# Gates on GpSimd from a copy by ScalarE, final states copied by fours, B loads ahead of C loads, sums three slots behind the scans

**Profiler page.** The page is one execution under the profiler, slowest core; times in us unless marked ns, Lnnn a source line. Parts: engine busy times, 40 slices in busy tenths (PEclk is TensorE's granted clock), DMA queues, the critical chain, the costliest instruction groups (busy, mean ns, idle before and its releaser), DMA issues.

```text
span 17496.0 us, 198937 instructions
## 1 busy us (share of the span) xinstructions
PE 15152.8 (87%) x33842; PEld 5676.7 (32%) x33842; DVE 16748.0 (96%) x18597; ACT 12367.2 (71%) x16724; POOL 13684.8 (78%) x14673
## 2 busy tenths in 40 slices
PE   1776889999988989889888988899989998999888
PEld 0332333333333333333333333333333333333333
DVE  8887999999999999999999999999999999999999
ACT  0112777777777777777777777777777777777776
POOL 0001888888888888888888888888888888888887
PEclk9898888889888888998988899898898889888898
DMA  4333888888888888888888888888888888888887
GB/s 174 111 116 121 293 291 293 288 295 293 290 292 289 291 288 296 291 294 291 293 291 290 292 291 295 289 293 291 294 291 291 291 290 295 292 292 289 291 293 262
DMA packets 1353751, 4807.98 MB, mean 275 GB/s; under 512 B 157016, under 2 KB 157536, under 8 KB 1337312
## 3 DMA queue, kind: packets, MB, share of 16 engines
q1 hardware_dynamic: 1317856, 4673.21, 78.7%
q0 software_dynamic: 35840, 134.23, 3.0%
HBM read 4571.69 MB, written 167.77 MB: 271 GB/s over the span
## 4 chain that ended last, share of the span: by engine, by line
PE 26%; DVE 22%; issue 20%; POOL 16%; ACT 14%; DMA 1%; DVEq 1%; POOLq 0%; ACTq 0%; SPq 0%
POOL arena L419 13%; DVE arena L1123 12%; PE PS L877 12%; ACT arena L657 5%; DVE arena L1075 4%; PE PS L799 2%; PE PS L772 2%; PE PS L874 2%; DVE PS L1114 2%; ACT xn L559 1%; PE PS L847 1%; POOL rlu L425 1%; PE PS L854 1%; ACT vab L569 1%; PE PS L807 1%
## 5 line engine op out<-in xcount | busy, mean ns | idle before, releaser
L419 POOL TENSOR_TENSOR arena<-arena 128x512 f32<-128x512 f32 x8192 | 10550.8, 1292 | 1045.5 <-DVE arena L1123 996.6
L1123 DVE TENSOR_TENSOR_SCAN arena<-arena,init,PS 128x512 f32<-128x512 f32 x8192 | 10415.7, 1271 | 0.0
L877 PE MATMUL PS<-arena,ident 128*128 128x512 f32 x16384 | 8231.1, 639 | 3.5 <-POOL arena L419 3.2
L657 ACT ACTIVATE arena<-dt,aneg 128x512 f32<-128x512 f32 x8192 | 5457.4, 713 | 590.9 <-DVE arena L1123 568.5
L1114 DVE TENSOR_TENSOR PS<-arena,PS 128x512 f32<-128x512 f32 x8192 | 5547.0, 677 | 294.1 <-DMA arena<-bc_scratch 177.4
L877 PEld LDWEIGHTS PS<-arena,ident 128*128 128x128 f32 x16384 | 3216.7, 204 | 4877.0 <-issue 3771.0
L413 POOL TENSOR_TENSOR init<-arena,keepc 128x2 f32<-128x2 f32 x4096 | 777.8, 190 | 943.4 <-DVE arena L1123 941.9
L840 PE MATMUL PS<-yn,wfc 64*128 64x512 f32 x1536 | 759.2, 853 | 677.2 <-POOL yn L448 677.2
L393 POOL DMA_DIRECT2D x_scratch<-arena x64 | 48.4, 756 | 1587.5 <-DVEq L1079 1536.5
L753 PE MATMUL PS<-arena,dgw 128*128 128x512 f32 x2048 | 941.4, 620 | 322.4 <-DVE dgw L1061 177.7
L799 PE MATMUL PS<-xn,wconv 128*128 128x512 f32 x2048 | 990.1, 606 | 123.2 <-ACT vab L569 123.2
(11 more groups left out here) (159 smaller groups left out, 14419.4 us busy)
## 6 DMA issues: line engine op xcount, KB each, us to landing
arena<-bc_scratch SPq DMA_DIRECT2D x8192, 512.0 KB, 5.5
xn<-xn SPq DMA_DIRECT2D x512, 128.5 KB, 4.5
arena<-in_x SPq DMA_DIRECT2D x64, 1024.0 KB, 4.7
x_scratch<-arena POOLq DMA_DIRECT2D x64, 1024.0 KB, 4.6
xl<-x_scratch SPq DMA_DIRECT2D x128, 512.0 KB, 7.3
fin<-x_scratch POOLq DMA_DIRECT2D x128, 512.0 KB, 9.8
out_y<-fin SPq DMA_DIRECT2D x128, 512.0 KB, 6.1
arena<-in_x SPq DMA_DIRECT2D x48, 1152.0 KB, 5.0
```

Of the source, the lines that this page charges most:

```text
L419: pool.tensor_tensor(prod[:, r, :], hst[:, r, :], crep[:, q % RING, :], ALU.mult).then_inc(q_prod, 1)
L657: act.activation(decay[:, q % DEEP, :], dt[:, j, c * T:(c + 1) * T], ACT.Exp, scale=aneg[:, n:n + 1]).then_inc(q_exp, 1)
L877: pe.matmul(PS[:, Y_BANK, :], ident[:, :], prod[:, q % DEEP, :], start=False, stop=(n == NS - 1), skip_group_check=True).then_inc(q_sum, 1)
L1123: dve.tensor_tensor_scan(hst[:, q % DEEP, :], decay[:, q % DEEP, :], PS[:, drive_bank(q), :], init[:, q:q + 1], ALU.mult, ALU.add).then_in ...
```

**Timings so far.**

| | us |
|---|---|
| median of three runs | 17,490.39 |
| the profiled execution, its time | 17,497.52 |
| its span on the core | 17,496.0 |
| VectorE (DVE) busy | 16,748.0 (96%) |
| TensorE (PE) busy | 15,152.8 (87%) |
| GpSimd (POOL) busy | 13,684.8 (78%) |
| ScalarE (ACT) busy | 12,367.2 (71%) |
| TensorE's mean granted clock, share of full | 0.898 |

**Reference program.**

```python
def mamba(x, W_in, W_conv, b_conv, W_xproj, W_dt, b_dt, A_log, D_par, W_outp):
    ...
    xc = jax.nn.silu(jnp.transpose(xt + b_conv[None, :, None], (0, 2, 1)))
    x_dbl = xc @ W_xproj.T
    dt = jax.nn.softplus(x_dbl[..., :RK] @ W_dt.T + b_dt)
    Bm = x_dbl[..., RK:RK + NS]
    Cm = x_dbl[..., RK + NS:]
    A = -jnp.exp(A_log)
    a = jnp.exp(dt[..., None] * A)
    bx = dt[..., None] * Bm[:, :, None, :] * xc[..., None]
    def step(h, inp):
        a_t, b_t, c_t = inp
        h = a_t * h + b_t
        y = jnp.einsum('bdn,bn->bd', h, c_t)
        return (h, y)
    h0 = jnp.zeros((Bt, DI, NS), x.dtype)
    _, ys = lax.scan(step, h0, ...)
    y = jnp.swapaxes(ys, 0, 1) + xc * D_par
    y = y * jax.nn.silu(z)
    return y @ W_outp.T
```

**Modification.** VectorE's gate is gone. ScalarE copies the finished sum from PSUM to `yz` (`y_take`), and GpSimd multiplies `yz` by silu(z) in place (`y_gate`), at slots 20 and 6 of the half unit where VectorE's gates stood at 21 and 5. The copy frees the PSUM bank for TensorE's next sum. GpSimd copies the final states to `init` for four slots at a time, not two, and the scan of every fourth slot waits for the product five slots back, where that of every second slot waited for the one seven back. The C load of a group is issued after the B load of the next group. TensorE's sums stand three slots behind the scans instead of four.

```diff
--- before.py
+++ after.py
@@ -31,12 +31,12 @@
 RING, RGRP = 8, 2
 NGRP = RING // RGRP
 DEEP = 8
-LEAD_DRV, LEAD_EXP, LAG = 1, 6, 4
+LEAD_DRV, LEAD_EXP, LAG = 1, 6, 3
 DBANKS, DU_BANK, Y_BANK, W_BANK, V_BANK = 3, 3, 4, 5, 7
 
 F_Z, F_ZC, F_CONV, F_SILU, F_BC, F_BCC, F_DT, F_ABS, F_E, F_LN = 0, 1, 2, 7, 8, 9, 10, 11, 12, 14
 F_X1, F_X2, F_DTS = 13, 17, 19
-B_YZ, B_OUTP, B_YMC, B_YVAR, B_YRSTD, B_YN = LAG + 1, 9, 10, 11, 13, 15
+B_TAKE, B_GATE, B_OUTP, B_YMC, B_YVAR, B_YRSTD, B_YN = (20, 6), (21, 7), 9, 10, 11, 13, 15
 B_FC1, B_GELU, B_FC1L, B_FC2, B_XI, B_XK = 18, 20, 21, 24, 26, 29
 U_HAT, U_MEAN, U_SQ, U_VAR, U_RSTD, U_XG, U_XN, U_XN1 = 2, (3, 5), (4, 6), 7, 8, (11, 30), 13, 31
 U_WOUT, U_FIN, U_RES = 29, 31, 3
@@ -227,6 +227,7 @@
         p_ab, p_e, p_w, p_ln, p_wm, p_x1, p_x2 = [sem(f"p_{n}") for n in ("abs", "exp", "1_plus_e", "log", "w_minus_1",
                                                                          "relu_plus_e", "dt_rest")]
         p_dts, p_bc, p_bcc, p_bcst = [sem(f"p_{n}") for n in ("dt_sum", "bc", "bc_copied", "bc_stored")]
+        k_y = sem("p_y_taken")
         k_yz, p_op, p_ysq, p_yvar, p_yln, p_yrs, p_yn = [sem(f"p_{n}") for n in ("yz", "outp", "ysq", "yvar", "yln", "yrs",
                                                                                "yn")]
         p_f1, p_g1, p_gel, p_f2, p_xi, p_xk = [sem(f"p_{n}") for n in ("fc1", "gelu_first", "gelu", "fc2", "xi", "xk")]
@@ -288,19 +289,25 @@
 
             sp.wait_ge(s_c, 1)
 
-            def load_bc(u, g):
+            def load_ring(u, g, w):
+                rep, loaded, used = ((brep, q_bload, q_drv), (crep, q_cload, q_prod))[w]
                 q = g * RGRP
                 j, c, n = q // NQ, q // NS % 2, q % NS
                 r = g % NGRP
-                if q % NQ == 0:
+                if q % NQ == 0 and w == 0:
                     sp.wait_ge(p_bcst, 16 * (2 * u + j + 1))
                     sp.sem_inc(q_turn, 1)
-                for rep, loaded, used, w in ((brep, q_bload, q_drv, 0), (crep, q_cload, q_prod, 1)):
-                    if not (isinstance(u, int) and u == 0 and q < RING):
-                        sp.wait_ge(used, u * (2 * NQ) + (q - RING + RGRP))
-                    sp.dma_start(rep[:, r * RGRP:(r + 1) * RGRP, :].rearrange("p r t -> p (r t)"),
-                                 bcd[j, c, w, n:n + RGRP, :].rearrange("(a r) t -> a (r t)", a=1).to_broadcast(
-                                     [P, RGRP * T])).then_inc(loaded[r], 16)
+                if not (isinstance(u, int) and u == 0 and q < RING):
+                    sp.wait_ge(used, u * (2 * NQ) + (q - RING + RGRP))
+                sp.dma_start(rep[:, r * RGRP:(r + 1) * RGRP, :].rearrange("p r t -> p (r t)"),
+                             bcd[j, c, w, n:n + RGRP, :].rearrange("(a r) t -> a (r t)", a=1).to_broadcast(
+                                 [P, RGRP * T])).then_inc(loaded[r], 16)
+
+            def load_b(u, g):
+                load_ring(u, g, 0)
+
+            def load_c(u, g):
+                load_ring(u, g, 1)
 
             def store_out(b, t, u):
                 sp.wait_ge(u_res, u * 16 + 16)
@@ -345,7 +352,12 @@
 
             def turn(b, t, v):
                 for g in range(whole):
-                    load_bc(v + 1, g)
+                    if g:
+                        load_b(v + 1, g)
+                        load_c(v + 1, g - 1)
+                    else:
+                        load_b(v + 1, 0)
+                        load_c(v, whole - 1)
                     beside(v + 1, g)
                     if g == late:
                         store_out(b, t, v)
@@ -355,7 +367,9 @@
             bc_store(0, 0)
             shift(0, 1)
             for g in range(whole):
-                load_bc(0, g)
+                load_b(0, g)
+                if g:
+                    load_c(0, g - 1)
                 beside(0, g)
             with sp.Fori(0, NB - 1) as b:
                 with sp.Fori(0, UPB) as t:
@@ -363,6 +377,7 @@
             with sp.Fori(0, UPB - 2) as t:
                 turn(NB - 1, t, sp.snap(t + (NB - 1) * UPB))
             turn(NB - 1, UPB - 2, NU - 2)
+            load_c(NU - 1, whole - 1)
             store_out(NB - 1, UPB - 1, NU - 1)
             sp.wait_ge(u_out, 16 * (NU + 1))
 
@@ -409,9 +424,9 @@
                 g = u * (2 * NQ) + q
                 r = q % DEEP
                 pool.wait_ge(q_scan, g + 1)
-                if q % 2 == 1:
-                    pool.tensor_tensor(init[:, q - 1:q + 1], hst[:, r - 1:r + 1, T - 1:T].rearrange("p r a -> p (r a)"),
-                                       keepc[:, :].to_broadcast([P, 2]), ALU.mult)
+                if q % 4 == 3:
+                    pool.tensor_tensor(init[:, q - 3:q + 1], hst[:, r - 3:r + 1, T - 1:T].rearrange("p r a -> p (r a)"),
+                                       keepc[:, :].to_broadcast([P, 4]), ALU.mult)
                 if q % RGRP == 0:
                     pool.wait_ge(q_cload[q // RGRP % NGRP], 16 * (2 * NQ // RING * u + q // RING + 1))
                 if not (isinstance(u, int) and u == 0 and q < DEEP):
@@ -442,6 +457,10 @@
                 pool.wait_ge(u_fin, u + 1)
                 pool.dma_start(fin[:, :, :].rearrange("p (a j) t -> p a j t", a=1),
                                x1s[bass.ds(u, 1)].rearrange("u p j t -> p u j t"), accum_op=ALU.add).then_inc(u_res, 16)
+
+            def y_gate(u, j, c):
+                pool.wait_ge(k_y, 2 * (2 * u + j) + c + 1)
+                pool.tensor_tensor(yz[:, c, :], yz[:, c, :], sz[:, j, c * T:(c + 1) * T], ALU.mult).then_inc(k_yz, 1)
 
             def y_norm(u, j):
                 pool.wait_ge(p_yrs, 2 * u + j + 1)
@@ -468,6 +487,10 @@
                                 dt_rest(fu, fj, c)
                             if s == F_DTS + c and exists(fu):
                                 dt_sum(fu, fj, c)
+                        if exists(bu) and s == B_GATE[1]:
+                            y_gate(bu, bj, 1)
+                        if exists(u) and s == B_GATE[0]:
+                            y_gate(u, j, 0)
                         if exists(bu) and s == B_YN:
                             y_norm(bu, bj)
                         for i in range(NJ):
@@ -605,6 +628,13 @@
                 wait(act, p_bcst, 16 * s)
                 act.activation(bct[:, :], PS[0:2 * 2 * NS, W_BANK, :], ACT.Copy).then_inc(p_bcc, 1)
 
+            def y_take(u, j, c):
+
+                s = 2 * u + j
+                wait(act, p_op, s)
+                act.wait_ge(q_sum, s * NQ + (c + 1) * NS)
+                act.activation(yz[:, c, :], PS[:, Y_BANK, :], ACT.Copy).then_inc(k_y, 1)
+
             def y_copy(u, j):
                 act.wait_ge(p_op, 2 * u + j + 1)
                 act.activation(yn[:, :], PS[:, V_BANK, :], ACT.Copy)
@@ -670,6 +700,10 @@
                                              (dt_log, F_LN), (bc_copy, F_BCC)):
                                 if s == at:
                                     step(fu, fj)
+                        if s == B_TAKE[1] and exists(bu):
+                            y_take(bu, bj, 1)
+                        if s == B_TAKE[0] and exists(u):
+                            y_take(u, j, 0)
                         if exists(bu):
                             for step, at in ((y_copy, B_YMC), (y_rstd, B_YRSTD), (gelus, B_GELU), (mix_out, B_XI)):
                                 if s == at:
@@ -870,7 +904,7 @@
 
                 n, c, j = q % NS, q // NS % 2, q // NQ
                 if n == 0:
-                    wait(pe, k_yz, (2 * u + j) * 2 + c)
+                    wait(pe, k_y, (2 * u + j) * 2 + c)
                     pe.matmul(PS[:, Y_BANK, :], dgd[:, :], xc[:, j, c * T:(c + 1) * T], start=True, stop=False,
                               skip_group_check=True)
                 pe.wait_ge(q_prod, u * (2 * NQ) + q + 1)
@@ -1118,31 +1152,19 @@
                 g = u * (2 * NQ) + q
                 dve.wait_ge(q_drv, g + 1)
                 dve.wait_ge(q_exp, g + 1)
-                if q % 2 == 0 and not (isinstance(u, int) and u == 0 and q < DEEP):
-                    dve.wait_ge(q_prod, g - (DEEP - 2))
+                if q % 4 == 0 and not (isinstance(u, int) and u == 0 and q < DEEP):
+                    dve.wait_ge(q_prod, g - (DEEP - 4))
                 dve.tensor_tensor_scan(hst[:, q % DEEP, :], decay[:, q % DEEP, :], PS[:, drive_bank(q), :],
                                        init[:, q:q + 1], ALU.mult, ALU.add).then_inc(q_scan, 1)
 
-            def y_gate(u, j, c):
-
-                s = 2 * u + j
-                dve.wait_ge(q_sum, s * NQ + (c + 1) * NS)
-                wait(dve, p_op, s)
-                dve.tensor_tensor(yz[:, c, :], PS[:, Y_BANK, :], sz[:, j, c * T:(c + 1) * T], ALU.mult).then_inc(k_yz, 1)
-
             def emit(u):
                 for j in range(2):
-                    bu, bj = last_of(u, j)
                     for s in range(NQ):
                         du, q = split_slot(j * NQ + s + LEAD_DRV)
```

(4 more changed lines are left out.)

**Effect.** Change in run time: +7.2%.

| us | before | after |
|---|---|---|
| median | 17,500.94 (17,477.02 to 17,512.11, 4 runs) | 18,757.03 (18,742.57 to 18,759.12, 4 runs) |
| ratio | | 1.0718, 95% interval 1.0699 to 1.0736 |
| span of the profiled execution | 17,496.0 | 18,755.9 |
| VectorE busy | 16,748.0 | 17,066.0 |
| TensorE busy | 15,152.8 | 15,296.9 |

The kernel is 1256 us slower.

A forecast was written before the change was run, and what follows sets the result against it. VectorE was taken to set the pace in the second stage; 17,490 - 435 (gates and waits) - 120 (B loads) + 25 (new waits) was written as 16,910 us. Predicted: 16,930 us, range 16,830 to 17,180, faster 0.90.

The forecast's parts named there:

- the 25 us allowed for new waits: Scans at the product five slots back, and TensorE waiting sooner for products: 25 us added to the time.
- GpSimd's gates to be free: GpSimd: 512 products, some 660 us, less 389 us of small copies; busy about 13,960 us, still well under VectorE's.
- The strongest way to slower: GpSimd's bursts, with gates waiting for ScalarE's copies, stop scans 5 us in each of 128 units: 640 us; slower had 0.06.
- The gates and the 122.9 us of waits: VectorE, second stage: 512 gates worth 312 us; with the waits for sums ahead of them, 435 us saved.
- the B loads' 177.4 us: VectorE's drives wait 177.4 us for B loads; issuing these one group earlier was to bring back about 120 us.
- 305 forecast: ScalarE: the copies cost 512 x 0.60 = 305 us on 12,367, off the path.
- GpSimd's lag of about three slots: GpSimd, extra work in slots 11 to 20: falls behind about three slots, close to the five-slot bound.

**Why the prediction was wrong.**

The forecast was 16,930 us, 560 us faster; measured was 18,757.03, 1256 us slower. (The sum behind the forecast, 17,490 - 435 - 120 + 25, is 16,960 us and not the 16,910 written there; the slip of 50 us changes nothing below.) Point by point:

- **The main cause of the loss is the place of the sums in TensorE's order.** With the sums three slots behind the scans, the first three sums of each run of 16 come to stand ahead of two products that ScalarE waits for: the second centring of the norm (slot 5) and the last fc1 product, of the MLP's first layer (slot 21). TensorE waits there for the sum bank and the third product, ScalarE loses its lead, and the scans wait 866.1 us for decays where they had waited for nothing. With only these two products put ahead of the sums again, three slots kept, the kernel took 17,912.46 us, 845 us less. On the kernel before, three slots alone cost 804 us (18,293.42 us, one run), part of it through waits for B loads, 485.0 us against 177.4.
- **The step that failed is the 25 us allowed for new waits, of the scans at the tighter ring and of TensorE, which "now waits sooner for the products".** The scans wait 1235.8 us, and TensorE itself 868.3 us for products, against 3.2 before. The step weighed TensorE's busy share and GpSimd's lag, and did not ask what stands behind the moved sums in TensorE's queue, nor who needs it. The trace of before had the signs: ScalarE already waited 553.4 us for that fc1 product and 390.5 us for the centring; in the changed kernel it is 1032.6 and 1415.5.
- **The prediction held GpSimd's gates to be free, since its busy time stays "well under VectorE's". That failed too.** The busy time came out as forecast, 13,930.5 us against 13,960. But GpSimd falls further behind (when one of its products ends, at most five later scans have ended, where it was at most three before), and its gap-free bursts then lie over VectorE's dt*x (dt times x, one instruction ahead of each run of 16 slots), which reads two SBUF tiles and has to wait until GpSimd lets it in: 2077 ns instead of 940, +582 us in the changed kernel. In the kernel with the two products ahead, putting the gates back on VectorE and taking out ScalarE's copies took off 451 us (17,461.70 us), although VectorE then does the gates itself, and dt*x fell from 2556 to 1507 ns. The Trainium skill, page "SBUF — State Buffer", section "SBUF: two separate sides", states this rule: a VectorE instruction with two SBUF inputs and a GpSimd instruction that reads SBUF lock the shared port pair against each other, for the whole instruction. The traces agree: with one of the two inputs in PSUM none of the 512 took over 697 ns, where the mean had been 2556. By that rule a wait would last to the end of one GpSimd instruction, 1.27 us; many of the measured ones went on through three more that followed without a gap (4.29 us), and there the measurement decides.
- **That port wait was worth less than its length.** In the kernel with the two products ahead, dt*x was made to read dt and a PSUM bank in place of dt and x (which leaves out the product). 965 us of the instruction's time went and the kernel became 455 us faster (17,456.96 us): 349 us came back as waits of the scans for products and 111 us as waits for decays. While VectorE stands in dt*x, GpSimd catches up.
- **The strongest way to slower was named as GpSimd's bursts stopping the scans through the tighter ring, 5 us a unit, 17,575 us.** That mechanism is real: 366.1 us, 2.9 us a unit, and with the states copied by twos and the old ring bound these waits vanished and the changed kernel took 18,370.68 us, 386 less (one run). It was neither the largest of the waits nor the first cause, and the range (to 17,180 us) did not reach it.
- **What was right.** The gates and the 122.9 us of waits ahead of them left VectorE, and so did the B loads' 177.4 us, all of them and not 120. ScalarE's copies took 296.5 us of busy time against 305 forecast, and GpSimd's lag of about three slots is what the trace of before shows. That GpSimd's busy time was met is in part luck: its gates and small copies brought +286 us, and the products with the C rows took 160 us less, for which other instructions made up.

In sum: 18,757 - 845 (order in TensorE's queue) - 451 (the gates' path over ScalarE and GpSimd, with port wait and lag) = 17,461, and that is within 0.2% of the kernel before. It is still some 530 us above the forecast: VectorE has its gates again, which the forecast put at 312 us, and the 297 us of waits that it is spared go into dt*x, which takes 290 us more than before. Not measured are: how the 451 us divide between port wait, GpSimd's lag and ScalarE's new wait of 733.4 us for GpSimd's gate; what the gates cost in the changed kernel as it stands, with both clashes at work; each of the two TensorE products put ahead by itself; and the order of the loads by itself.

**What to carry to other kernels.**

When work is moved within an in-order engine by even one slot, list what now stands behind it and who needs that: a wait costs everything behind it in the queue, and a busy share of 82 to 87% says nothing of it. Before work goes to GpSimd because it has time left, look at where its longest gap-free bursts lie, and which VectorE instructions with two SBUF inputs stand under them. A ring that gets tighter and a helper engine that gets more work should not come in one change, since each uses up the same slack: with the port wait taken away, the scans waited 475.9 us at the tighter ring.

**What the runs showed of the hardware.**

A VectorE tensor_tensor with both inputs in SBUF can wait through several GpSimd instructions, not one: 4.29 us, from the end of one product of 1.27 us through three more without a gap, ending 0.57 us after the last (0.55 to 0.57 us in each of the eight long ones looked at). GpSimd then stood 2.75 us, waiting for the next scan. In the kernel before the same instruction at slot 47 got in after one (1.71 us), and the GpSimd product behind it took 1.73 us. What makes the difference was not found.

TensorE's granted clock, 1.00 from 10,086 to 10,088 us, fell towards the end of a wait of 3.01 us to 0.50, the lower of its two levels (1.2 and 2.4 GHz), and stayed there up to 10,095 us. The pair of products that opens a sum took 2.08 us instead of 1.13. From there to the centring TensorE took 6.50 us for eight instructions; in the kernel before, ten such took 4.40 us at a granted clock of 1.00. By an estimate from these figures, 3 of the 8.47 us that ScalarE stood are the clock's.
